# Regrouping the leaky and exponential work of an eight-head graph attention loop, with new orders of four engine queues

## The edit

The tiles are grouped in four runs, of 3, 2, 3 and 3 tiles, in place of five, of 3, 3, 2, 2 and 1. VectorE does the leaky relu of the last run, tiles 8 to 10, in one instruction, where it had two, one over tiles 8 and 9 and one over tile 10. ScalarE keeps the first three runs and has four exponentials per head in place of five. The order of instructions in the loop is new on GpSimd, ScalarE, VectorE and TensorE, and the projected sums of a head go to the other PSUM half, one tile earlier.

```diff
-RUNS = [(0, 3), (3, 6), (6, 8), (8, 10), (10, 11)]
-ON_DVE = (3, 4)
+RUNS = [(0, 3), (3, 5), (5, 8), (8, 11)]
+ON_DVE = (3,)
...
-            first = 3 * (((h + 2) * T + 1 + 1) % 2)
+            first = 3 * (((h + 2) * T + 1) % 2)
...
             for h in range(H + 1):                      # GpSimd
-                for t in range(6, 11):
+                for t in range(4, 11):
                     z0(h - 1, t)
                 if h == 1:
                     residual()
-                for t in range(3):
-                    z0(h, t)
+                z0(h, 0)
                 added(h - 2)
-                for t in range(3, 6):
+                for t in range(1, 4):
                     z0(h, t)
...
             for h in range(H + 1):                      # ScalarE
-                exp(h - 1, 4)
+                prelu(h - 1, 2)
+                for n in range(1, 4):
+                    exp(h - 1, n)
                 prelu(h, 0)
+                if h == 0:
+                    proj_copy()
+                prelu(h, 1)
                 if h == 0:
                     act.wait_ge(guard_set, 1)
                 exp(h, 0)
                 sums_copy(h - 1)
-                prelu(h, 1)
-                if h == 0:
-                    proj_copy()
-                exp(h, 1)
-                prelu(h, 2)
-                exp(h, 2)
-                exp(h, 3)
...
             for h in range(H + 1):                      # VectorE
-                for t in range(5, 11):
+                pick(h - 1, 1)
+                if h == 1:
+                    guards_found()
+                for t in range(2, 11):
                     pick(h - 1, t)
+                scaled_sums(h - 2)
                 leaky(h - 1, 3)
-                scaled_sums(h - 2)
                 pick(h, 0)
-                pick(h, 1)
-                if h == 0:
-                    guards_found()
-                leaky(h - 1, 4)
-                for t in range(2, 5):
-                    pick(h, t)
...
-                if h >= 2 and t == 1:                   # in u1(h, t)
+                if h >= 2 and t == 0:
                     pe.wait_ge(num_scaled, h - 1)
...
-                pe.wait_ge(z_ready, (h + 2) * T + 0)    # in sums_back(h)
+                pe.wait_ge(z_ready, (h + 2) * T - 1)
...
+            u1(0, 4)                                    # TensorE
             for h in range(1, H + 2):
+                weigh(h - 2, 7)
+                u1(h - 1, 5)
                 weigh(h - 2, 8)
-                u1(h - 1, 4)
-                u1(h - 1, 5)
-                weigh(h - 2, 9)
                 u1(h - 1, 6)
                 u1(h - 1, 7)
+                weigh(h - 2, 9)
+                u1(h - 1, 8)
                 weigh(h - 2, 10)
-                u1(h - 1, 8)
                 u1(h - 1, 9)
+                u1(h - 1, 10)
+                sums_back(h - 2)
                 weigh(h - 1, 0)
-                u1(h - 1, 10)
                 weigh(h - 1, 1)
+                weigh(h - 1, 2)
                 u1(h, 0)
-                weigh(h - 1, 2)
-                sums_back(h - 2)
+                u1(h, 1)
                 weigh(h - 1, 3)
                 weigh(h - 1, 4)
-                u1(h, 1)
                 weigh(h - 1, 5)
                 u1(h, 2)
+                u1(h, 3)
                 weigh(h - 1, 6)
-                weigh(h - 1, 7)
-                u1(h, 3)
+                u1(h, 4)
```

## The program it belongs to

```python
e = S1[rows[:, None], kidx] + S2[rows[None, :], kidx]      # kidx = clip(edges, 0, 7), edges = adj (0 or 1)
e = jnp.where(valid, jax.nn.leaky_relu(e, negative_slope=0.2), 0.0)
attn = jax.nn.softmax(e, axis=1)
out = jnp.einsum('ijh,jhd->ihd', attn, V.reshape(n, h, d)).reshape(n, h * d)
out = out @ Pw + Pb
```

## The kernel as it stood

| quantity | us |
|---|---|
| time, median of 3 runs (349.65 to 351.79) | 351.44 |
| the profiled execution's time | 351.5 |
| its span | 349.4 |
| VectorE busy over the span | 289.6 |
| TensorE busy | 294.4 |
| ScalarE busy | 241.8 |
| GpSimd busy | 193.5 |
| in a steady head: u1 of a tile (6 matmuls) | 0.76 |
| weigh of a tile (8 matmuls) | 1.45 |
| exp of a run of three tiles | 3.68 |
| prelu of three tiles, of two tiles | 3.58, 2.44 |

### Profiler output for the unedited kernel

One profiled execution on the slowest core, in us unless ns is written; L12 is line 12 of the kernel. 1 busy time (PEld: TensorE's weight loads), 2 busy tenths in 40 slices (PEclk: granted clock), 3 DMA queues, 4 the chain that ended last, 5 costly groups with the idle time before them and its releaser, 6 DMA issues.

```text
span 349.4 us, 4791 instructions
## 1 busy us (share of the span) xinstructions
PE 294.4 (84%) x1943; PEld 180.8 (52%) x1943; DVE 289.6 (83%) x336; ACT 241.8 (69%) x149; POOL 193.5 (55%) x152
## 2 busy tenths in 40 slices
PE   2995649798899899799799899898998985889990
PEld 2984638563545356366365464464564553733340
DVE  5368783868689999999999999999999935469974
ACT  2566239151997999999999999999999991230010
POOL 8921131207949869769689599599598131200012
PEclk9999977955569999999999999999999999558997
DMA  6992000002020020020020110200000000000001
GB/s 218 344 308 92 3 1 2 0 6 88 0 81 0 0 81 0 3 79 2 0 79 2 44 37 0 81 0 2 0 2 1 2 0 0 0 2 0 0 15 25
DMA packets 6362, 13.99 MB, mean 40 GB/s; under 512 B 3844, under 2 KB 3884, under 8 KB 6342
## 3 DMA queue, kind: packets, MB, share of 16 engines
q1 hardware_dynamic: 5412, 12.99, 11.3%
q0 software_dynamic: 480, 0.65, 0.7%
q10 hardware_dynamic: 450, 0.07, 0.1%
HBM read 13.24 MB, written 0.39 MB: 39 GB/s over the span
## 4 chain that ended last, share of the span: by engine, by line
DVE 53%; issue 19%; PE 17%; ACT 6%; POOL 3%; DMA 1%; SPq 0%; POOLq 0%; DVEq 0%
DVE Z L730 27%; DVE Z L818 6%; DVE Z L738 5%; PE PS L868 3%; ACT Z L441 3%; PE PS L984 3%; POOL STAT L291 3%; DVE STAT L552 2%; ACT Z L452 2%; PE PS L861 1%; PE PS L853 1%; PE PS L931 1%; PE PS L971 1%; DVE CEN L556 1%; DVE SQ L560 1%
## 5 line engine op out<-in xcount | busy, mean ns | idle before, releaser
L307 POOL TENSOR_SCALAR Z<-ROW,B 128x1354 f32<-128x1354 f32 x88 | 147.2, 1683 | 43.0 <-PE PS L984 33.6
L730 DVE COPY_PREDICATED Z<-AT,PS 128x1354 f32<-128x1354 uint16 x88 | 141.9, 1696 | 5.8 <-PE PS L971 4.3
L984 PE MATMUL PS<-Z,XG 128*64 128x384 f32 (+2 forms) x704 | 135.5, 465 | 1.8 <-ACT Z L452 1.4
L452 ACT ACTIVATE Z<-Z,NEGC 128x4062 f32<-128x4062 f32 (+2 forms) x40 | 110.4, 2779 | 7.4 <-DVE Z L738 6.4
L971 PE MATMUL PS<-TERMS,LHS 128*64 128x512 bf16 (+1 forms) x528 | 88.8, 383 | 16.5 <-DVE Z L730 16.3
L984 PEld LDWEIGHTS PS<-Z,XG 128*64 128x64 f32 (+1 forms) x704 | 64.5, 137 | 36.3 <-issue 20.7
L441 ACT ACTIVATE Z<-Z 128x4062 f32<-128x4062 f32 (+1 forms) x24 | 77.0, 3207 | 3.2 <-DVE Z L730 3.2
L971 PEld LDWEIGHTS PS<-TERMS,LHS 128*64 128x64 bf16 x528 | 36.8, 114 | 59.0 <-DVE Z L730 38.2
L291 POOL TENSOR_TENSOR STAT<-STAT 128x4 f32<-128x4 f32 (+1 forms) x12 | 11.6, 967 | 99.3 <-DVE STAT L564 99.3
L738 DVE SCALAR_TENSOR_TENSOR Z<-Z 128x2708 f32<-128x2708 f32 (+1 forms) x16 | 49.1, 3066 | 0.0
L868 PE MATMUL PS<-XS,AT 128*128 128x193 bf16 (+1 forms) x242 | 26.5, 271 | 3.3 <-DVE XS L540 2.5
(11 more groups left out here) (175 smaller groups left out, 240.9 us busy)
## 6 DMA issues: line engine op xcount, KB each, us to landing
Z<-in_adj_dram SPq DMA_DIRECT2D x10, 677.0 KB, 10.0
ROW<-a_rows_dram SPq DMA_DIRECT2D x7, 677.0 KB, 3.9
Z<-in_adj_dram SPq DMA_DIRECT2D x1, 391.4 KB
X<-in_x_dram SPq DMA_DIRECT2D x1, 320.0 KB
out_dram<-Y SPq DMA_DIRECT2D x2, 128.0 KB
ROW<-in_L_gnn_Qw_dram POOLq DMA_DIRECT2D x1, 128.0 KB, 5.8
ROW<-in_L_gnn_Kw_dram POOLq DMA_DIRECT2D x1, 128.0 KB, 6.4
ROW<-in_L_gnn_Vw_dram POOLq DMA_DIRECT2D x1, 128.0 KB, 7.1
```

The lines of the kernel that those rows point to most:

```text
L307: nc.gpsimd.tensor_scalar(Z[:, t, 0:N], ROW0[h % 2][:, :], 1.0, B0[:, t, h:h + 1], ALU.mult, ALU.add).then_inc(z0_ready, 1)
L452: nc.scalar.activation(Z[:, lo:hi, 0:N], Z[:, lo:hi, 0:N], ACT.Exp, bias=NEGC[:, h:h + 1]).then_inc(p_ready, 1)
L730: nc.vector.copy_predicated(Z[:, t, 0:N], AT[:, t, 0:N].bitcast(U16), U[g % 2]).then_inc(z_ready, 1)
L984: ins = mm(out_ap, XG[0:k, t, :], lower(t, 6 * n + part, 6 * n + part + 2 * tiles - 1), start=first, stop=last)
```

## Measured

Change in run time: +1.8%.

The changed kernel took 357.98 us (median of 4 runs, 356.95 to 358.07) beside 350.54 us for the kernel before (349.44 to 351.79): a ratio of 1.0185, 95% interval 1.0158 to 1.0211. Its profiled span is 355.9 us. It is slower by 7.4 us, outside the predicted range and on the other side.

What follows compares the result with a forecast made beforehand. VectorE bounded the old loop; after the change ScalarE would be as tight, with a period of about 24.2 us. Seven heads save 0.6 us each: 351.4 - 4.2 + 1.2 = 348.4 us; predicted 348.5 us, 345.3 to 352.5 us.

Steps and rivals of the forecast that it cites:

- Bound of the loop before: Steady head of 24.81 us: VectorE, busy 24.78 us, bounds the loop, with ScalarE 0.9 us and TensorE 1.9 us behind.
- about 1.8 us lost beside GpSimd: VectorE's two leaky instructions: 6.39 us per head holds 4.56 us undisturbed work; the rest is lost beside GpSimd's tile building.
- the leaky put at 5.4 us: VectorE's one leaky instruction over three tiles: 4.4 us undisturbed, estimated at 5.4 us beside GpSimd.
- The 1.0 us that the prediction gained on VectorE: VectorE's work per head falls to about 23.8 us; the full 1.0 us was not expected as saving.
- the two ratios of disturbed to undisturbed time: VectorE's leaky instructions beside GpSimd and with it idle: 3.67 against 3.00 us for two tiles, 2.72 against 1.56 for one.
- the chain that was to limit the head to 24.2 us: From ScalarE's exponential of tiles 5 to 7 through TensorE to the next prelu: some 4.1 us against 3.68 us of work.
- ScalarE's saving: ScalarE's lone-tile exponential, 1.43 us, joins a run of three: about 0.24 us saved, leaving 23.7 us needed per head.
- The longer end: End of the kernel: the last exponential covers three tiles, all weighed after it, adding 1.2 us.
- The stated way to the other side: Fuller TensorE order stalls VectorE's picks about 1 us a head; with the longer end 356 us; slower by over 1%: 0.10.

## Review

### Why the prediction was wrong

The prediction said 348.5 us (345.3 to 352.5) and gave a slowdown of over 1% a chance of 0.10. The kernel went from 350.54 us to 357.98 us.

**The main cause.** VectorE's leaky relu over three tiles keeps GpSimd from running for its whole 4.38 us, and the new order puts it directly ahead of the two picks whose tiles GpSimd has still to build. In each head (one period of the loop) the build of tile 0 stood at 5.20 us instead of 1.38, the addition of the sums, 1.55 us, came behind it and the build of tile 1 behind that, and VectorE waited 1.30 and 1.18 us. The head grew from 24.81 to 26.13 us. With the leaky replaced by a maximum over the same elements, which leaves out the leaky relu of these tiles, also lasts 4.38 us, reads SBUF once and writes three numbers, the build of tile 0 took 1.40 us, both waits were gone, the head took 24.27 us and the kernel 347.36 us. With the leaky kept, TensorE weighing tile 0 ahead of the sums' projection and GpSimd adding after its builds, the head took 24.25 us and the kernel 346.32 us, 1.3% less than the kernel before (351.15 us beside it).

The Trainium skill says in "SBUF — State Buffer", section "SBUF: two separate sides", that the pair of ports shared by VectorE and GpSimd is "an exclusive lock, not a bandwidth split", held for the whole instruction. The traces agree: 5.20 us for a build of 1.38 us under a leaky of 4.38 us. The same page, section "Who interferes with whom", counts a VectorE instruction with two SBUF inputs among those that contend with a GpSimd instruction that reads SBUF, and says that `tensor_reduce` never does on trn2. The traces agree here too: 5.20 us beside the leaky and 1.40 us beside the maximum.

**Bound of the loop before: right as read, and the loss misread in kind.** VectorE was busy 24.78 of the 24.81 us of a head. The prediction saw that the two leaky instructions took 6.39 us where they needed 4.56, about 1.8 us lost beside GpSimd. It took that for mutual slowing in proportion. It was waiting in line, each engine for the other. GpSimd in the trace before, in a steady head and in the last:

```profile
177.31 1.40 POOL L307 TENSOR_SCALAR Z<-ROW,B 128x1354 f32<-128x1354 f32 x1 [0.39 <-PE PS L984]
179.17 3.63 POOL L307 TENSOR_SCALAR Z<-ROW,B 128x1354 f32<-128x1354 f32 x1 [0.46 <-PE PS L984]
...
185.68 1.42 POOL L307 TENSOR_SCALAR Z<-ROW,B 128x1354 f32<-128x1354 f32 x1
...
281.38 2.80 POOL L315 TENSOR_TENSOR Y<-Y,BACK 128x704 f32<-128x704 f32 x1 [8.36 <-DVE BACK L749]
```

The leaky of two tiles was issued at 177.86 us, 0.85 us before a build ended, and took 0.67 us more than its undisturbed 3.00; the lone tile's was issued at 185.78 us, 1.3 us before a build ended, and took 1.16 us more than its 1.56. The next build was issued at 179.17 us, under the leaky of two tiles, and ended 1.27 us after it. Nor was GpSimd idle beside the lone tile's leaky of 1.56 us in the last head, as the prediction took it to be: an addition issued 0.17 us after that leaky's start stood at 2.80 us, where the others take 1.55. So the hold on GpSimd could be read before the change was made.

**The step that failed: the leaky put at 5.4 us, slowed in part, and with no term for what it does to GpSimd.** It took 4.38 us, the undisturbed value, since GpSimd had nothing to run when it began (it had idled 4.45 us for TensorE). VectorE lost nothing there and GpSimd lost it all: 3.9 us of holding on the build of tile 0. The 1.0 us that the prediction gained on VectorE was in fact 1.9 us, and 2.66 us of waits came in its place. The prediction never asked which GpSimd instruction would meet the leaky in the new order, and who would want its result next. In the order before, tiles 0 and 1 were built ahead of the leaky and the held one was tile 2, which VectorE wanted only after two picks and another leaky. The 5.4 us was also said to lie between the two ratios of disturbed to undisturbed time; it is the lower one (4.4 x 3.67 / 3.00 = 5.4), and the upper one gives 7.7 us.

**ScalarE and the chain that was to limit the head to 24.2 us: the number came out, the path did not.** The prediction expected ScalarE to set the period: 23.7 us of its own work and about 0.5 us of waiting, because the projection of tile 2 stands behind the weighing of tile 5, which waits for the exponential of tiles 5 to 7. With the leaky replaced by the maximum the pick of tile 2 did wait 0.93 us for that projection, and the head took 24.27 us. But the chain that ended last had no ScalarE in it: TensorE ran without a pause from the projection of the sums to that of tile 2, 11.2 us, and eight picks led back to the next projection of the sums. The terms missed in opposite directions: ScalarE was busy 23.3 us, not 23.7, and from the end of that exponential to the next prelu 4.55 us passed (184.02 to 188.57 us), not 4.1. With the leaky kept and the two instructions moved, the 24.25 us came from yet another chain, led by GpSimd's builds. That all three come to about 24.2 us is in part luck. In the changed kernel ScalarE's saving, sized at 0.24 us a head and measured as 0.6 us of busy time (23.91 to 23.31), was worth nothing, as ScalarE waited 2.8 us a head for picks.

**The longer end: the wait sized about right, the end as a whole not longer.** It was put at 1.2 us. The wait between the last exponential and the copy of the sums, while TensorE weighs, went from 2.37 to 3.85 us, 1.5 us more. Over the whole last head, from its first pick to that copy, the time fell from 33.85 to 33.32 us.

**The stated way to the other side: near in size, wrong in path.** It named late projections and late buffer releases by TensorE, about 1 us a head and 356 us (355.4 by its own terms: 351.4, seven heads 0.4 us longer each, and 1.2 for the end). The release of tile 0 is indeed part of it, as it comes just after the leaky has begun; but of 2.66 us of new waits 2.48 us are for GpSimd, and with the same order of releases and a VectorE instruction that reads once they vanish.

**Was the merge itself the fault?** The kernel before with its last two runs of tiles made one, and all queues otherwise in the old order, took 353.48 us, 0.7% more than the kernel before. By its trace the longer leaky delays the division behind it, and with it the PSUM bank for which TensorE then waits 0.91 us a head; a later pick waits 1.19 us for TensorE, and none waits for GpSimd. So the merge did not pay in the old order, and in the new one it lost by one flaw that two moved instructions mend. Of the two, the addition moved behind the builds gave 352.71 us, and tile 0's early weighing alone 351.78 us; both were needed for 346.32 us.

### What to carry to other kernels

Before a long VectorE instruction with two operands in SBUF is placed, look which GpSimd instruction will be issued during it, and who waits for that result: it comes out late by the rest of the VectorE instruction, and so does everything behind it in GpSimd's queue. Let what VectorE needs right after be built ahead of it, and leave to GpSimd only work that is wanted late. An instruction whose duration in the trace is above its undisturbed one may not be slow but waiting inside its own bar, as the build of 5.20 us was; take the other engine's start and end times, and see whether they add up.

### What the runs showed that was not expected

- The time for which GpSimd is kept out stands in its busy time, not in its idle time: the build of tile 0 reads as 5.20 us busy, and the addition as 5.63 us where, with tile 0 weighed early, the leaky met it instead. GpSimd's busy time over the span went up from 193.5 to 197.9 us while it did the same work.
- With the leaky cut into one instruction for each of its three tiles, a waiting GpSimd build did not get in after the first piece of 1.56 us, but after the second; the third then read 2.68 us. The cut therefore gave one handover for three pieces, and moved the time by less than 1 us (357.11 against 357.98 us).
- What the hold costs is set by the order around it. The same 4.38 us leaky costs 2.48 us of waits for GpSimd a head when tiles 0 and 1 are still to be built, and 0.56 us when tile 0 is built ahead of it and the addition comes later.
- Picks, which read one operand from SBUF and one from PSUM, do not hold GpSimd: eight builds beside them took 11.04 us, 1.38 us each.
